# Moving a transpose of the last attention from the head of a TensorE step to behind the step's dense matmuls

## The edit

In every fourth step TensorE transposes the probabilities of one piece of the last attention (stage 4). Before, that instruction and its wait stood ahead of the step's pairs and dense sum; now they stand behind them, ahead of the scores of the next piece. Stage 6, the product with the values, stays at the head of its step. No instruction is added or taken away, and the other engines' programs are the same.

```diff
                         codes(i + 1, t // 16, t % 16)
                     if isinstance(i, int) and i == -2:
                         fold_tiles(t)
-                    for lag in (4, 0):
-                        g, b, stage = back_at(i, t, lag)
-                        if valid(g):
-                            back(g, b, stage)
+                    g, b, stage = back_at(i, t, 4)
+                    if valid(g) and stage == 6:
+                        back(g, b, stage)
                     g, d, k = dense_at(i, t)
                     if valid(g):
                         dense_pairs(g, d, k)
                     g, d, k = dense_at(i, t - 1)
                     if valid(g):
                         dense_sum(g, d, k)
+                    g, b, stage = back_at(i, t, 4)
+                    if valid(g) and stage == 4:
+                        back(g, b, stage)
                     if t % BACK_STEPS == 0 and valid(i):
                         scores(i, t // BACK_STEPS)
```

## The computation

```python
h = tok_embeddings(x)                       # three n-gram tables
h = h + softmax_attention(norm(h))
h = h + routed_ffn(norm(h))
h = h + linear_attention_and_mlp(norm(h))
# last block, per head of 8:
k = einsum('bnhk,bnhkd->bnhd', kv_scores, keys_table[ind])    # 16 rows per head and token
v = einsum('bnhk,bnhkd->bnhd', kv_scores, values_table[ind])
sim = einsum('bihd,bjhd->bhij', q, k)
attn = softmax(where(causal, sim, neg), axis=-1)
out = einsum('bhij,bjhd->bhid', attn, v)
h = h + out @ Wo
```

## Where the time went without the edit

| what | value |
|---|---|
| time, median of 3 runs (range) | 12144.46 us (12139.67 to 12153.43) |
| profiled execution: time, span | 12134.57 us, 12132.8 us |
| TensorE matmuls busy | 9773.6 us (81%) |
| VectorE / GpSimd / ScalarE busy | 76% / 74% / 60% |
| mean granted TensorE clock | 0.92 |
| chain of waits, shares | VectorE 36%, TensorE 36%, issue 12%, VectorE's sequencer 8%, ScalarE 3% |
| the transpose that moves (L1420) | 1024 times, 320 ns mean |
| idle TensorE ahead of it | 1047.2 us, of which 1029.0 for ScalarE's `b_probs` (L728) |
| pairs: L1353, L1355 | 4096 times 409 ns, 8192 times 290 ns |
| dense sum: L1366 | 16384 matmuls, 408 ns mean |

### Profiler output for the unedited kernel

One profiled execution on the slowest core, in us unless ns is written; L12 is line 12 of the kernel. 1 busy time (PEld: TensorE's weight loads), 2 busy tenths in 40 slices (PEclk: granted clock), 3 DMA queues, 4 the chain that ended last, 5 costly groups with the idle time before them and its releaser, 6 DMA issues.

```text
span 12132.8 us, 264230 instructions
## 1 busy us (share of the span) xinstructions
PE 9773.6 (81%) x52099; PEld 7113.9 (59%) x52099; DVE 9267.8 (76%) x45115; ACT 7292.5 (60%) x23169; POOL 9035.6 (74%) x8651
## 2 busy tenths in 40 slices
PE   6878788888787888888878888888788888787887
PEld 4555555555565555555655555556555555555555
DVE  5777777777777777777777777777777777777776
ACT  4656566566665666665656565656566665665665
POOL 3777777777777777777777777777777777777776
PEclk8999999999999999999999999999999999999998
DMA  5444444444444444444444444444444444444443
GB/s 162 112 111 109 112 109 114 107 115 108 113 110 113 111 111 110 111 110 111 111 112 110 111 111 111 110 111 110 111 107 112 109 113 108 113 110 112 109 113 93
DMA packets 1333107, 1353.92 MB, mean 112 GB/s; under 512 B 277592, under 2 KB 1157180, under 8 KB 1296636
## 3 DMA queue, kind: packets, MB, share of 16 engines
q1 hardware_dynamic: 1053836, 777.94, 25.6%
q0 software_dynamic: 277744, 558.79, 19.0%
HBM read 1249.56 MB, written 86.13 MB: 110 GB/s over the span
## 4 chain that ended last, share of the span: by engine, by line
DVE 36%; PE 36%; issue 12%; DVEq 8%; ACT 3%; POOL 2%; DMA 2%; ACTq 0%; SPq 0%; POOLq 0%
PE dense_ps L1366 13%; DVE tile_store L1038 5%; DVE onehot L978 4%; DVE onehot L975 4%; PE pair_ps L1353 4%; PE kv_ps L1389 4%; PE pair_ps L1355 3%; DVE tile_store L1033 3%; DVE bars L897 2%; DVEq L974 2%; POOL rows L494 2%; DVE pairs L941 2%; PE turn_ps L1411 2%; DVE pos L924 1%; DVE pos L913 1%
## 5 line engine op out<-in xcount | busy, mean ns | idle before, releaser
L494 POOL DMA_INDIRECT rows<-folded_dram,row_index x8192 | 8576.5, 1047 | 2826.4 <-issue 2722.3
L1366 PE MATMUL dense_ps<-pair_weight,table 128*128 128x256 f32 x16384 | 4627.8, 408 | 2.5 <-ACT pair_weight L686 2.4
L1366 PEld LDWEIGHTS dense_ps<-pair_weight,table 128*128 128x128 f32 x16384 | 3030.2, 206 | 386.8 <-issue 12.0
L686 ACT ACTIVATE pair_weight<-pair_ps 128x512 f32<-128x512 f32 x4096 | 2443.6, 597 | 1180.8 <-PE pair_ps L1355 1133.0
L706 ACT ACTIVATE rows<-rows,weight 128x128 f32<-128x128 f32 x8192 | 2812.1, 395 | 87.3 <-DMA rows<-folded_dram,row_index 78.6
L1353 PE MATMUL pair_ps<-bars,barred 128*128 128x512 bf16 x4096 | 1675.3, 409 | 359.5 <-DVE bars L897 315.8
L1355 PE MATMUL pair_ps<-tile_store,sel 96*128 96x256 bf16 x8192 | 1692.2, 290 | 0.0
L897 DVE TENSOR_TENSOR bars<-rankB,countB 128x1024 bf16<-128x1024 bf16 x2048 | 1403.8, 685 | 46.2 <-PE pair_ps L1355 11.2
L1355 PEld LDWEIGHTS pair_ps<-tile_store,sel 96*128 96x128 bf16 x8192 | 849.5, 104 | 655.3 <-issue 142.6
L1420 PE MATMUL turn_ps<-C,b_probs 128*128 128x128 f32 x1024 | 327.5, 320 | 1047.2 <-ACT b_probs L728 1029.0
L1389 PE MATMUL kv_ps<-C,rows 128*128 128x128 f32 x8192 | 1066.7, 273 | 0.0
(11 more groups left out here) (203 smaller groups left out, 14591.3 us busy)
## 6 DMA issues: line engine op xcount, KB each, us to landing
tile_store<-z_dram SPq DMA_DIRECT2D x512, 512.0 KB
tile_store<-piece_dram SPq DMA_DIRECT2D x2048, 96.0 KB
rows<-folded_dram,row_index POOLq DMA_INDIRECT x8192
rankB<-code_dram SPq DMA_DIRECT2D x2048, 64.0 KB
countB<-code_dram SPq DMA_DIRECT2D x2048, 32.0 KB
piece_dram<-pieces SPq DMA_DIRECT2D x256, 192.0 KB
rows<-in_tables_t SPq DMA_DIRECT2D x16, 1024.0 KB, 5.9
code_dram<-code SPq DMA_DIRECT2D x256, 64.0 KB, 1.6
```

The lines of the kernel that those rows point to most:

```text
L494: return nc.gpsimd.indirect_dma_start(out=dst, out_offset=None, in_=table, in_offset=bass.IndirectOffsetOnAxis(ap=index, axis=0))
L686: nc.scalar.activation(pair_weight[:, k % 2, :], pair_ps[k % 2][:, :], ACT.Exp).then_inc(pair_weight_ready, 1)
L1366: last = mm(dense_ps[:, 0:COLS], table[:, d, 2 * k + jh, :], pair_weight[:, k % 2, COLS * jh:COLS * (jh + 1)], start=(k == 0 and jh == 0), ...
```

## On the chip

About level: a run takes 0.36% more time than it did.

The kernel took 12182.33 us (12158.68 to 12195.94) where the kernel before took 12142.56 us in the same rounds: a ratio of 1.0036, interval 1.0020 to 1.0051. The change made it 0.36% slower. The profiled execution took 12179.36 us, its span is 12177.5 us.

What follows compares the result with a forecast made beforehand. TensorE and VectorE were taken to set the time in turns, each with 36% of the chain of waits; about 20 us of at most 37 us gained takes 12144 to about 12125 us, 8 times in 10 between 12075 and 12165.

Steps and rivals of the forecast that it cites:

- The waits only change their names: At the step's head, TensorE's 1029.0 us wait for exponentials becomes waits for VectorE's bars and the weights; almost nothing gained.
- 369 waits times 0.1 us, half of it on the path, about 20 us: TensorE resumes 0.1 us earlier in 369 waits: 37 us at most, about 20 us where TensorE sets the end.
- The pairs inside the long waits keep the clock up: Pairs run inside TensorE's long waits keep its clock up: faster than forecast, unsized; chance 0.34 for faster by over 0.2%.
- Slower by the later copy, 68 us: On ScalarE the transposed probabilities' copy delays the value rows' copy in VectorE's 243 waits: 68 us, 12212 us; chance 0.17.

## Looking back

### Why the prediction was wrong

It forecast 12125 us, 0.16% less than before and so within 0.2%, and the kernel took 12182 us, 0.36% slower. The main cause is TensorE's clock. The change lets TensorE run ahead, to where it waits for VectorE's normalized rows anyway. Two of those waits, in steps 42 and 50 of an iteration's 64, grew from 1.56 to 1.94 us and from 1.93 to 2.19 us, and behind the second the granted clock fell to half in 41 of 60 iterations where it had in 9. With eight matmuls added in that wait, their result read by nobody, the drops there went to 0 of 60 and the changed kernel took 12070.78 us, while the kernel before with the same matmuls took 12102.42 us (the kernel before itself: 12134.15 us in those rounds).

- **"The waits only change their names": right.** The prediction said that TensorE, let past the wait for the exponentials, would next wait for VectorE's bars and for the weights. Its 1029.0 us for the exponentials went down to 7.6, its wait for the bars rose from 315.8 to 1315.9 us, and 56.2 us for the weights came. Almost nothing of the large wait was to be had, as forecast.
- **"369 waits times 0.1 us, half of it on the path, about 20 us": right in sign, and not the whole sum.** With the move left out of two steps of 64 the kernel took 12121.58 us, 0.19% under the kernel before. With the drops at step 50 out of both kernels the change is worth 32 us in the medians, at the edge of the noise.
- **The step that failed: time that TensorE gains ahead of another engine's wait was taken as harmless where it is no gain.** The sum counted a gain where TensorE sets the end, nothing where VectorE does, and no loss of clock anywhere. But a TensorE that is ahead of VectorE is idle for as much longer in one piece. At step 42 that was 0.38 us, and it made the clock fall in 26 of 60 iterations where it never had. In those 26 it did not fall at step 48, as it had in 57 of 60 iterations before, where that cost nothing. So TensorE came to step 50 unslowed, waited 2.19 us, and the clock fell there in all 26. The work behind step 50 runs back to back, so the half-speed stretch, some 1.9 us longer, goes straight into the time: 32 drops more in 60 iterations are about 60 us, and the stretch from step 36 to step 56 grew by 64.7 us. The drops at steps 42 and 48 cost little by themselves, since TensorE waits for VectorE again behind them: in the changed kernel with the eight matmuls the stretch took 57.27 us on average in the 13 iterations with a drop at step 42, the same in the 45 with one at step 48, and 57.21 in the 2 without any.
- **"The pairs inside the long waits keep the clock up": the wrong way round.** The prediction saw that half-speed stretches cost more than the transposes, and hung a faster time on it. The pairs go ahead by the little that they can, and the idle time appears again, in one longer piece, at the next wait: time at half speed rose from about 1941 to 2143 us, worked out from the mean granted clock (0.920 and 0.912). Where half speed falls counts more than how much there is: with the move left out of two steps the mean clock of the traced execution was 0.916, and the kernel was still faster than before.
- **"Slower by the later copy, 68 us": the other side came true, but not by this.** VectorE's wait for the value rows grew by 78 us (506.5 to 584.2), close to the size named. With the two copies swapped on ScalarE it fell back to 518.0 us, and the kernel still took 12162.84 us against 12128.7 before, 0.31% slower. And with the move in two pieces of sixteen alone the wait was already 559.0 us, so it did not grow by the later copy alone.

On the levels: the pairs' matmul took 0.38 us at full clock and 0.63 us behind the drop, the group of four dense matmuls 1.03 and 1.92 us. The Trainium skill (TensorE: Matmul & The Clock Gate, "What's actually happening") says that the array runs at one of two levels, 1.2 GHz after idling and 2.4 GHz after sustained work. The trace agrees, with the durations just named, and its clock records hold these two levels alone. It also says that how many matmuls run slowly varies between runs of one kernel, because the monitor runs freely of the kernel. The first half agrees with the six executions of the changed kernel, whose mean granted clock went from 0.910 (12195.94 us) to 0.914 (12158.68 us); no run here shows the reason.

What stays open: which iterations have the drop. At step 50 it came behind 126 of 141 waits of 2.08 us or more and behind none of 159 shorter ones, and the shorter ones all followed a drop at step 48; but why an iteration drops at step 42, at 48 or at neither is not known, so the counts of a new order could not be foretold (23 where 9 were expected, 29 where 40 were). No run breaks the wait at step 42 alone, so its share in the loss is read from the traces. Only one execution of each kernel is in a trace.

### What to carry to other kernels

When an engine is let ahead of a wait, follow it to the next one: if another engine ends that wait anyway, the gain becomes idle time in one longer piece, and on TensorE that piece can cost the clock for work that is on the path. Read the granted clock and the matmul durations behind each wait, stretch by stretch and iteration by iteration, before counting a gain there: a slow stretch that costs nothing can hold up what comes behind it, and with it gone the next wait grows. Where such a wait can't be shortened, a few matmuls into unused PSUM just ahead of it are cheap: eight of them (1.04 us together) took 0.23% off the kernel before and 0.9% off the changed one.

### What the runs showed of the hardware that was not expected

- Idle times under 2 us, between stretches of dense matmuls, were followed by a fall of the granted clock to half: at step 42 of the changed kernel, 1.94 us in the median, in 26 of 60 iterations; at step 48 of the kernel before, some of 1.85 us. At step 42, 1.56 us never was in 60 iterations, and in the kernel with the value rows copied first 1.85 us was not in 60 either, though a wait of 1.85 us was in the changed kernel. So the length alone does not decide.
- A drop at step 42 was never followed by one at step 48, in 53 iterations of three kernels; the wait at step 48 was then 0.75 us in the median in the changed kernel, where it was 2.07 with a drop at step 48.
- Eight matmuls of 1.04 us in all, their result read by nobody, ended the drop behind a wait that was 2.19 us long (41 of 60 to 0 of 60); the idle time left was 1.28 us.
- Moving one 0.3 us transpose behind a step's dense matmuls in 2 of 64 steps changed a kernel of 12134 us by 0.25%, with the same instructions.
